# The wb subtraction issued before the odd slot's projection evictions, two small transfers moved to GpSimd's queue, and finer waits on XnT

**Profiler page.** The page is one execution under the profiler, slowest core; times in us unless marked ns, Lnnn a source line. Parts: engine busy times, 40 slices in busy tenths (PEclk is TensorE's granted clock), DMA queues, the critical chain, the costliest instruction groups (busy, mean ns, idle before and its releaser), DMA issues.

```text
span 5156.7 us, 45463 instructions; the slowest of 8 cores (5141.5 to 5156.7 us)
## 1 busy us (share of the span) xinstructions
PE 2878.9 (56%) x11472; PEld 1097.6 (21%) x11472; DVE 2174.6 (42%) x2630; ACT 3061.7 (59%) x2321; POOL 97.3 (2%) x204
## 2 busy tenths in 40 slices
PE   1166565665656565666656564656556565655535
PEld 1022121222212121222212121212222121211212
DVE  4434444343434444443434343443434343443344
ACT  2127576675757575666757575766767585868200
POOL 0000000000000000000000000000000000000000
PEclk9976565666565665656566656656566656555657
DMA  2200000000000000000000000000000000000211
GB/s 77 64 7 1 9 2 1 9 1 9 2 9 1 9 2 10 1 1 9 2 9 1 9 2 10 1 9 1 2 9 1 9 2 9 1 1 2 99 33 66
DMA packets 42920, 64.15 MB, mean 12 GB/s; under 512 B 12992, under 2 KB 31424, under 8 KB 41664
## 3 DMA queue, kind: packets, MB, share of 16 engines
q1 hardware_dynamic: 36288, 61.03, 3.8%
q0 software_dynamic: 6400, 0.22, 0.1%
HBM read 50.39 MB, written 8.39 MB: 11 GB/s over the span
## 4 chain that ended last, share of the span: by engine, by line
PE 42%; DVE 29%; issue 11%; ACT 9%; DMA 8%; DVEq 1%; SPq 0%; ACTq 0%; POOLq 0%
DVE wb L503 20%; PE pA L517 15%; PE pp L333 12%; PE pS L480 6%; ACT Ebc L498 4%; PE pp L364 3%; DVE k2row L402 3%; DMA Wst<-w_in 2%; ACT Lb L489 2%; DMA Kaug<-k2row 2%; DMA rsrow<-A_sb 2%; DMA Qaug<-k2row 1%; PE pS L837 1%; PE pS L683 1%; PE pp L398 1%
## 5 line engine op out<-in xcount | busy, mean ns | idle before, releaser
L517 PE MATMUL pA<-wb,Vs 128*65 128x512 bf16 x2048 | 862.7, 568 | 1471.2 <-DVE wb L503 1471.2
L489 ACT ACTIVATE Lb<-pS 128x1024 f32<-128x1024 f32 x1024 | 1027.3, 1018 | 962.5 <-PE pS L480 956.2
L503 DVE TENSOR_TENSOR wb<-Ea,Ebc 128x2048 bf16<-128x2048 f32 x512 | 1173.1, 2291 | 290.5 <-ACT Ebc L498 247.5
L498 ACT ACTIVATE Ebc<-Lb 128x2048 bf16<-128x2048 f32 x512 | 970.6, 1896 | 151.3 <-DVE wb L503 144.5
L480 PE MATMUL pS<-Qaug,Kaug 66*128 66x512 bf16 x2048 | 933.1, 561 | 191.4 <-ACT Lb L489 124.9
L495 ACT ACTIVATE Ea<-Lb 128x2048 f32<-128x2048 f32 x512 | 977.9, 1910 | 77.3 <-ACT Lb L489 3.4
L517 PEld LDWEIGHTS pA<-wb,Vs 128*65 128x65 bf16 x2048 | 291.2, 143 | 2024.0 <-issue 1998.1
L333 PE MATMUL pp<-XnT,Wbf 128*64 128x512 bf16 x2048 | 655.1, 479 | 24.6 <-DVE Wbf L318 24.6
L371 DVE CAST Vs<-pp 128x64 bf16<-128x64 f32 x512 | 112.2, 224 | 719.7 <-PE pp L364 718.1
L364 PEld LDWEIGHTS pp<-Wbf,XnT 128*128 128x128 bf16 x4096 | 298.4, 131 | 251.8 <-issue 246.4
L333 PEld LDWEIGHTS pp<-XnT,Wbf 128*64 128x64 bf16 x2048 | 251.9, 133 | 420.7 <-issue 323.2
(11 more groups left out here) (83 smaller groups left out, 1120.2 us busy)
## 6 DMA issues: line engine op xcount, KB each, us to landing
xst<-x SPq DMA_DIRECT2D x32, 512.0 KB, 3.8
Wst<-w_in SPq DMA_DIRECT2D x128, 128.0 KB, 2.2
XT<-xT SPq DMA_DIRECT2D x8, 1024.0 KB, 17.6
y<-XT SPq DMA_DIRECT2D x32, 256.0 KB, 2.3
wst<-w_out SPq DMA_DIRECT2D x8, 512.0 KB, 4.6
wst<-w_ffn SPq DMA_DIRECT2D x8, 512.0 KB, 3.9
Kaug<-k2row POOLq DMA_DIRECT2D x128, 1.0 KB, 1.5
H<-Htmp SPq DMA_DIRECT2D x32, 64.0 KB, 2.0
```

The costliest lines, as they stand in the source:

```text
L489: st("scalar", lambda e, ps=ps, sb=(r // 2) % 2, half=r % 2: e.activation(out=Lb[sb][:, half * 1024:half * 1024 + 1024], in_=pS[ps][:], fu ...
L498: st("scalar", lambda e, s=s: e.activation(out=Ebc[:], in_=Lb[s % 2][:], func=AF.Exp, scale=-1.5, bias=LN2EPS), waits=[(s_c3, s)], inc=s_c2)
L503: st("vector", lambda e, s=s: e.tensor_tensor(out=wb[s % 2][:], in0=Ea[s % 2][:], in1=Ebc[:], op=ALU.subtract), waits=[(s_c2, 2 * s + 2), ...
L517: st("tensor", lambda e, hb=hb, stile=stile, ws=s % 2, half=r % 2, k=k, bk=bk: e.matmul(pAb[bk][0:65, :], Vs[hb][:, stile * 65:stile * 65 ...
```

**Old kernel.**

| | before |
|---|---|
| median of three runs | 5157.71 us (5154.04 to 5157.78) |
| the profiled execution's own time | 5158.21 us |
| span of the trace (slowest core) | 5156.7 us |
| busy: PE, DVE, ACT, POOL | 2878.9, 2174.6, 3061.7, 97.3 us |
| chain that ended last | PE 42%, DVE 29%, issue 11%, ACT 9%, DMA 8% |
| L489 logarithm (Lb), one | 1018 ns, two in a step |
| L495 and L498 exponentials (Ea, Ebc), one | 1910 and 1896 ns |
| L503 subtraction (wb), one | 2291 ns |
| L480 score matmul (pS), one | 561 ns |

**Reference program.**

```python
# x: (4, 4096, 1024) float32; 16 heads, Q, K, V, G of 64 columns each
xn = layernorm(x)
P = xn @ W_in + b_in                       # split per head in Q, K, V, G
W = (1e-4 + cdist(Q, K)) ** -2
W = W / (1e-4 + sum(W, axis=-1))
x = x + (G * (W @ V), heads joined) @ W_out + b_out
x = x + layernorm(x) @ sign(weight).T
```

**Modification.**

`emit_c3`, the subtraction to wb, is appended directly behind the step's two exponentials, ahead of the odd slot's spliced projection group instead of behind it. Two transfers of the epilogue (the row of sums to `rsrow`, and the odd heads' block of H) are issued by GpSimd instead of SP. The semaphore `s_xnt` counts the 32 row tiles of XnT one by one, and the projections wait for the tiles that they read.

```diff
@@ -233,7 +233,8 @@
             if t == 0 and half == 0:
                 w0.append((s_misc, SETUP_DMA))
             pt_cycle(trs, ev, pe_waits=w0)
-    st("vector", lambda e: e.nop(), waits=[(s_ptf, s_ptf.n)], inc=s_xnt)
+    for t in range(NST):
+        st("vector", lambda e, t=t: e.nop(), waits=[(s_ptf, 2 * (t + 1))], inc=s_xnt)
     LN1_XNT = s_xnt.n
     sfree("xnf1", "xnf0", "xst1", "xst0", "sqscr")
     sfree("pT1", "pT0")
@@ -336,7 +337,8 @@
                             XnT[:, c * SLEN + n * 512:c * SLEN + (n + 1) * 512],
                             start=(c == 0), stop=(c == NCH - 1))
                     fns.append(f)
-                pp_cycle(fns, evac(n), pe_waits=[(s_wcast, wc_done), (s_xnt, LN1_XNT)])
+                pp_cycle(fns, evac(n),
+                         pe_waits=[(s_wcast, wc_done), (s_xnt, min(LN1_XNT, 4 * n + 4))])
 
         def q_ev(n):
             def f(e, ppt, n=n, hb=hb, h=h):
@@ -369,7 +371,7 @@
 
             def v_ev(e, ppt, t=t, hb=hb):
                 return e.tensor_copy(out=Vs[hb][:, t * 65:t * 65 + 64], in_=ppt[0:128, 0:64])
-            pp_cycle(fns, v_ev, pe_waits=[(s_wcast, wc_done), (s_xnt, LN1_XNT)])
+            pp_cycle(fns, v_ev, pe_waits=[(s_wcast, wc_done), (s_xnt, min(LN1_XNT, t + 1))])
 
         def g_ev(n):
             def f(e, ppt, n=n, hb=hb, h=h):
@@ -534,7 +536,7 @@
            waits=[(s_wcons, 2 * (r_end + 1)), (s_epi, max(0, s_epi.n - 5)),
                   (s_rsd, max(0, s_rsd.n - 16))], inc=s_e1)
         e1n = s_e1.n
-        st("sync", lambda e, asl=asl: e.dma_start(out=rsrow[:], in_=A_sb[asl][64:65, :]),
+        st("gpsimd", lambda e, asl=asl: e.dma_start(out=rsrow[:], in_=A_sb[asl][64:65, :]),
            waits=[(s_e1, e1n), (s_rn, s_rn.n), (s_epi, max(0, s_epi.n - 2))],
            inc=s_rsd, inc_n=16)
         rsn = s_rsd.n
@@ -590,7 +592,7 @@
                 op0=ALU.add, op1=ALU.mult),
                waits=[(s_epi, s_epi.n), (s_hdma, s_hdma.n)], inc=s_epi)
             epn = s_epi.n
-            st("sync", lambda e, qc=qc, ec=ec: e.dma_start(
+            st("gpsimd", lambda e, qc=qc, ec=ec: e.dma_start(
                 out=H_ec[ec][64:128, qc * 512:(qc + 1) * 512], in_=Htmp[:]),
                waits=[(s_epi, epn)], inc=s_hdma, inc_n=16)
         if qc == NQC - 1:
@@ -608,6 +610,7 @@
         emit_c1(r)
         if r % 2 == 1:
             emit_c24(r // 2)
+            emit_c3(r // 2)
         nxt_head_start = (r + 1) % (NQC * NREG) == 0
         if r + 1 < NTOT and not nxt_head_start:
             emit_S(r + 1)
@@ -629,8 +632,6 @@
         if slot_in_head == 0:
             flush_w()
         splice(slot_in_head + 1, NQC * NREG)
-        if r % 2 == 1:
-            emit_c3(r // 2)
         if r + 1 < NTOT and nxt_head_start:
             emit_S(r + 1)
     emit_A(NTOT - 2)
```

**Effect.** New time over old: 0.9497, so faster.

The changed kernel takes 4896.42 us, median of eight runs (4891.32 to 4901.67; a ninth, at 4913.11, is on record outside this median), beside 5156.34 us for the kernel before. The ratio is 0.9497, 95% interval 0.9487 to 0.9507: 260 us less.

What follows compares the result with a forecast made beforehand. Attention fills most of the span, its Q, K and G steps bound by a loop through two in-order streams; 5158 - 360 - 20 + 40 - 20 + 20 gives about 4820 us, range 4700 to 4950.

Steps and rivals of the forecast that it cites:

- The main cause: Q, K and G steps: wb stands behind the odd slot's eviction, closing a loop through two in-order streams, 10.2 us a round.
- The step length: Q, K and G steps fall from 10.2 to about 7.2 us, TensorE's clock not falling: about 360 us saved over 15 heads.
- The rival: Q, K and G steps: TensorE at 1.2 GHz, long matmuls fill 10.2 us, about 5230 us; chance of slower 0.04.
- the two losses of 40 and 20: Squares with KQsq behind wb cost some 40 us; GpSimd's slower issue of the 64 rsrow transfers costs 20 us.
- The loop that is left: Over two steps through scores, logarithm, Ea, Ebc, wb and pA; ScalarE alone needs 5.85 us a step, about 7.2 expected.
- V steps: Steps with the V projection spliced in, near 6 us already, save perhaps 20 us in all.
- the passage between heads: Head boundary: no loss priced separately; weights fetched ahead spare a 2.35 us wait at about half of the heads, 20 us.
- the squares: KQsq behind wb and next scores behind its matmul: about 9.6 us against 9.4 and 9.1, some 40 us over 90 steps.
- weights fetched ahead: With the epilogue's transfers off SP, one wait of 2.35 us is spared at about half of the heads, 20 us.
- The small terms: Weights fetched ahead save 20 us, GpSimd's slower rsrow issue gives 20 us back, finer XnT waits gain nothing.
- GpSimd's issue: Epilogue: slower issue of the 64 rsrow transfers, some 0.3 us each, costs 20 us.
- The finer XnT waits: Gain nothing, since the first weights' casts stand behind all of the normalisation in VectorE's stream.

**Why the prediction was right, and where its sum was off.**

The forecast was 4820 us (4700 to 4950), and the kernel took 4896.42 instead of 5156.34 us: 260 us less, where about 340 were forecast.

**The main cause was named rightly.** The subtraction to wb stood in VectorE's stream behind the eviction of the odd slot's projection group, and TensorE's next product with V waited for wb, so each step went once round both streams. With the subtraction moved ahead of that eviction and nothing else changed the kernel took 4880.81 us; with everything else of the change but that, 5169.17. The kernel before took 5159.40 in the same runs. The gain is the place of one instruction in an in-order stream, and no work was removed.

**The step length was right, but its reason had two halves.** The forecast had the steps into which the Q, K and G projections are spliced fall from 10.2 to about 7.2 us, 360 us in all, and said that TensorE's clock should not fall. In the K projection the steps measure 6.2 and 7.2 us by turns, and the sum over the Q, K and G steps fell by 331 us (1006 + 293 to 731 + 237). The clock did not only hold: over the K steps the granted clock rose from 0.83 to 1.00, and the eight long matmuls of a step's first projection group went from 3.49 to 1.84 us. With the old order and 11 idle matmuls run while TensorE waited for wb, these steps fell by 168 us (to 873 + 258) and the kernel took 4983.52 us. So about half of what the Q, K and G steps gained can be had from the clock alone; the other half, by difference, needs the odd group out of the loop. No run has the new order at the lower clock, so how the two share the gain in the kernel after is not shown. That the Trainium skill's page "TensorE: Matmul & The Clock Gate", Part 1, calls the throttled state the default that activity releases agrees with this: more matmuls made the kernel 176 us faster. The rival, that TensorE falls to 1.2 GHz and the steps stay at 10.2 us, did not happen (its price of 5230 us was some 12 above 5158 plus the two losses of 40 and 20 that the forecast names).

**The loop that is left was right.** The forecast saw a loop over two steps through scores, logarithm, exponentials, wb and pA. The chain of waits shows it at 13.4 us for two steps in the K projection, and VectorE's wait for Ebc ahead of wb grew from 247.5 to 775.9 us.

**V steps gained more than forecast:** 48 us (1289 to 1241) instead of 20. The same eviction stood ahead of wb there; with wb moved alone these steps sum to 1241 us as well, and with everything but that to 1284.

**The step that failed is the passage between heads.** The forecast priced the squares (the last groups of a projection, which square Q and K into KQsq) at +40 us over 90 equal steps, each going from 9.4 and 9.1 to 9.6 us because KQsq now stands behind wb; by these lengths it is 32. For the steps themselves that was right: from 9.2 to 9.6 us, in the sum 692 to 720. But the last squares of a head also hold the first scores of the next one, which wait for the transfer of their row; their KQsq, matmul, eviction and transfer now all come after wb. The next head's scores begin 6.9 us after wb begins, before 2.1, at 15 passages. For the passage the sum had only the 20 us that weights fetched ahead save, and it became 56 us longer (378 to 434). With the old order kept in the squares' slots alone, the passage fell to 362 us, the squares to 683, and the kernel took 4808.40 us, 88 us below the kernel after. So of the 80 us that are missing from the forecast 340, the passage is 76 (56 longer in place of 20 shorter) and the Q, K and G steps are 29; the V steps give 28 back and the squares 12, and the rest is small. Without what the V steps and the squares gave back, the total would have come near the upper end of the range, at about 4936 us.

**The small terms are small, but they are a loss.** GpSimd's issue makes an epilogue's path 0.38 us longer (4.15 to 4.53 us; forecast 0.3), and the epilogue steps are 24 us longer. Weights fetched ahead shorten the passages by 11 us net with wb left where it was (forecast 20). The finer XnT waits gain nothing, as forecast, but they do cost: 31 more empty VectorE instructions take 4.6 us ahead of the first weights' casts. Together these parts are a loss of about 10 us with wb in its old place (5169.17 beside 5159.40).

**What to carry to other kernels.**

In a software pipeline of in-order engines, look for a consumer's input that stands behind an unrelated eviction, and follow the loop that this closes through the other engine; moving one instruction can be worth more than any faster instruction. Then ask of each kind of work that is spliced into the same place what the new order puts behind the moved instruction, and price the last one before a barrier by itself, since its whole chain and not its own length is exposed there. And where the granted clock is seen to fall behind TensorE's waits, as here, count a shorter wait twice, once for the wait and once for the clock at which the next matmuls run.

**What the runs showed of the hardware.**

Adding work to a waiting TensorE made the kernel faster: 11 unused matmuls in each Q, K and G step took it from 5159.40 to 4983.52 us. With them TensorE was busy for 33.22 of 34.28 us in the K steps, at a granted clock of 1.00. In the kernel after, gaps of 1.39 to 1.52 us ahead of every other product with V left the clock at 1.00 in these steps. In the kernel before, gaps of 2.66 and 2.79 us ahead of two of these products were each followed by eight matmuls, at a granted clock of 0.52 and 0.51, nearly all at the 1.2 GHz level, and the mean over the K steps was 0.83. An empty instruction that waits on a semaphore and counts another up is not free either: 31 more of them took 4.6 us of VectorE's stream, about 0.15 us each.
